# Cross-attention on one core: one constant fill moved ahead of the others, and three edits at the two ends

### What does this kernel compute?

```python
Q = (query @ Wq.T + bq).reshape(B, Sq, 16, 16).transpose(0, 2, 1, 3)
K = (key_value @ Wk.T + bk).reshape(B, Skv, 16, 16).transpose(0, 2, 1, 3)
V = (key_value @ Wv.T + bv).reshape(B, Skv, 16, 16).transpose(0, 2, 1, 3)
attn = softmax(einsum('bhqd,bhkd->bhqk', Q, K) / 4.0, axis=-1)
context = einsum('bhqk,bhkd->bhqd', attn, V).transpose(0, 2, 1, 3).reshape(B, Sq, 256)
x = context @ W_o.T + b_o + query
mu, var = mean(x), mean((x - mu) ** 2)      # over the last axis
out = (x - mu) / sqrt(var + 1e-5) * ln_gamma + ln_beta
```

### Which lines change?

- SP issues the fill of stack 0 alone first, then the load of batch 2, the copies of stack 0 and the load of batch 3, then the three other fills. The issue of the ones no longer stands behind the load of batch 2. TensorE's slot 0 waits for the first fill only, slot 1 for the others.
- In the last batch, scores of odd steps are written to `max_ps`, and a step waits for the exponentials of two steps earlier.
- The last batch is normalised by DVE in place of POOL, with the same four instructions.
- The high parts of batch 0 are made by ACT, the low parts by POOL as before.

```diff
@@ SP
-            slot(FIRST_SLOT, FIRST_SLOT % RING)
             sp.wait_ge(fourth_set, 1)
             sp.wait_ge(ones_set, RING + 2)
...
             sp.wait_ge(ones_in, 32)
-            for r4 in range(RING):
+            def fill_fourth(r4, landed):
                 sp.dma_start(stack[r4][PLACE_ROWS - 1:P:PLACE_ROWS].rearrange("p l a m s -> p l a (m s)").bitcast(F32),
-                             fourth).then_inc(fourth_in, 16)
-            for n in range(FIRST_SLOT + 1, LOOP_FROM):
+                             fourth).then_inc(landed, 16)
+            fill_fourth(0, fourth_first_in)
+            slot(FIRST_SLOT, FIRST_SLOT % RING)
+            slot(FIRST_SLOT + 1, (FIRST_SLOT + 1) % RING)
+            for r4 in range(1, RING):
+                fill_fourth(r4, fourth_in)
+            for n in range(FIRST_SLOT + 2, LOOP_FROM):
                 slot(n, n % RING)
@@ TensorE
+        def scores_of(b, s):
+            return max_ps if isinstance(b, int) and b == B - 1 and s % 2 else score_ps
...
-                wait(pe, exp_done, PAIRS * b + s)
+                dst = scores_of(b, s)
+                if isinstance(b, int) and b == B - 1 and s > 0:
+                    pe.wait_ge(max_done, PAIRS * B)
+                    pe.wait_ge(exp_done, PAIRS * b + s - 1)
+                else:
+                    wait(pe, exp_done, PAIRS * b + s)
...
-            pe.wait_ge(fourth_in, 16 * RING)
+            pe.wait_ge(fourth_first_in, 16)
             slot(0, 0)
             bias_product()
+            pe.wait_ge(fourth_in, 16 * (RING - 1))
@@ ACT
-                                     score_ps[:, :, :, :].rearrange("p e t s -> p (e t s)"),
+                                     scores_of(b, s)[:, :, :, :].rearrange("p e t s -> p (e t s)"),
...
+            for a in range(2):
+                act.wait_ge(xc_in[0] if a else x_first_in, 16)
+                nc.scalar.copy(xc_hi[0][:, a], xc_raw[0][:, a]).then_inc(xc_hi_done, 1)
@@ DVE
+            def normalise_last():
+                b, bp = B - 1, (B - 1) % 2
+                dve.wait_ge(rstd_done, B)
+                dve.wait_ge(stored[bp], 8 * (b - bp))
+                for t in range(KT):
+                    nc.vector.tensor_scalar(normed[bp][:, t, :], z[bp][:, t, :], mean_var[bp][:, t, 0:1],
+                                            rstd[bp][:, t:t + 1], ALU.subtract, ALU.mult).then_inc(norm_done, 1)
+                dve.wait_ge(norm_done, KT * B)
+                nc.vector.tensor_tensor(normed[bp][:, :, :], normed[bp][:, :, :],
+                                        row_params[:, 1, :].unsqueeze(1).broadcast_to([P, KT, D]), ALU.mult).then_inc(gamma_done, 1)
+                dve.wait_ge(gamma_done, B)
+                nc.vector.tensor_tensor(normed[bp][:, :, :], normed[bp][:, :, :],
+                                        row_params[:, 2, :].unsqueeze(1).broadcast_to([P, KT, D]), ALU.add).then_inc(beta_done, 1)
...
+            dve.wait_ge(beta_done, B - 1)
+            normalise_last()
@@ POOL
-                if isinstance(b, int) and b == 0:
-                    pool.wait_ge(xc_in[0] if a else x_first_in, 16)
-                else:
+                if not (isinstance(b, int) and b == 0):
                     pool.wait_ge(xc_in[bp], 16 * (b - bp) + 32 - 16 * (1 - bp))
...
-                nc.gpsimd.tensor_tensor(xc_hi[bp][:, a], xc_raw[bp][:, a],
+                if not (isinstance(b, int) and b == 0):
+                    nc.gpsimd.tensor_tensor(xc_hi[bp][:, a], xc_raw[bp][:, a],
...
+                norm = live(n - 4) and not (isinstance(n, int) and n - 4 == B - 1)
...
-                if live(n - 4):
+                if norm:
                     normalise(n - 4, r4)
```

More of the change, by code:

```diff
@@ L131, in xattn_kernel @@
         weights_split, consts_done, ones_set = sem("weights_split"), sem("consts_done"), sem("ones_set")
-        fourth_set, rows_cleared = sem("fourth_set"), sem("rows_cleared")
+        fourth_set, rows_cleared, fourth_first_in = sem("fourth_set"), sem("rows_cleared"), sem("fourth_first_in")
         bias_prod, bias_out_done = sem("bias_prod"), sem("bias_out_done")
@@ L366, in scores @@
                         rows = slice(HALF * side, HALF * (side + 1))
-                        mm = nc.tensor.matmul(score_ps[:, side, t, :], stack[r4][rows, pl, 1, m, t * P:(t + 1) * P],
+                        mm = nc.tensor.matmul(dst[:, side, t, :], stack[r4][rows, pl, 1, m, t * P:(t + 1) * P],
                                               stack[r4][rows, pl, 0, m, :], start=True, stop=True)
@@ L624, in split_xc @@
                     wait(pool, v_full, b - 1)
-                nc.gpsimd.tensor_tensor(xc_hi[bp][:, a], xc_raw[bp][:, a],
+                if not (isinstance(b, int) and b == 0):
+                    nc.gpsimd.tensor_tensor(xc_hi[bp][:, a], xc_raw[bp][:, a],
                                         one_col[:, :].unsqueeze(2).broadcast_to([P, KT, S]),
-                                        ALU.mult).then_inc(xc_hi_done, 1)
+                                            ALU.mult).then_inc(xc_hi_done, 1)
                 if before_low:
@@ L658, in slot @@
             def slot(n, r4):
+                norm = live(n - 4) and not (isinstance(n, int) and n - 4 == B - 1)
                 later = live(n + 3) and not (isinstance(n, int) and n + 3 < 2)
                 if later:
-                    split_xc(n + 3, (r4 + 3) % 2, 0, (lambda: before_norm(n - 4, r4)) if live(n - 4) else None)
-                elif live(n - 4):
+                    split_xc(n + 3, (r4 + 3) % 2, 0, (lambda: before_norm(n - 4, r4)) if norm else None)
+                elif norm:
                     before_norm(n - 4, r4)
-                if live(n - 4):
+                if norm:
                     normalise(n - 4, r4)
```

### What does the profiler show before the change?

How to read it: one execution, slowest core, us unless ns; L and a number is a source line. 1 busy time by engine, 2 the same in 40 slices (tenths; PEclk the granted TensorE clock), 3 DMA queues, 4 the chain that set the end, 5 groups by cost and what they waited for, 6 DMA issues and landing times.

```text
span 669.1 us, 16763 instructions
## 1 busy us (share of the span) xinstructions
PE 592.1 (88%) x6148; PEld 434.0 (65%) x6148; DVE 502.7 (75%) x779; ACT 424.9 (64%) x705; POOL 348.0 (52%) x295
## 2 busy tenths in 40 slices
PE   3258999999999998999999998999989999997772
PEld 3245677777767776777767776777767777765451
DVE  7146788888878887888878887888868888888722
ACT  1105767777666776777666766777657677776660
POOL 6222335555556666455555666455556655423347
PEclk9759999999999999999999999999989999999997
DMA  6943433344544432444444432345443333233111
GB/s 190 210 164 120 148 120 113 129 131 161 163 162 162 145 133 95 129 146 160 163 162 160 140 128 97 129 157 161 163 161 131 131 135 126 94 129 130 35 34 47
DMA packets 59798, 90.17 MB, mean 135 GB/s; under 512 B 4317, under 2 KB 38237, under 8 KB 59597
## 3 DMA queue, kind: packets, MB, share of 16 engines
q1 hardware_dynamic: 59724, 89.05, 41.1%
HBM read 26.68 MB, written 8.39 MB: 52 GB/s over the span
## 4 chain that ended last, share of the span: by engine, by line
PE 67%; DVE 13%; issue 8%; ACT 6%; SPq 2%; POOL 2%; DMA 1%; POOLq 0%; DVEq 0%; ACTq 0%
PE bank_b L242 15%; PE ctx_ps L341 14%; PE max_ps L355 13%; DVE row_max L504 8%; PE bank_a L242 7%; PE score_ps L367 7%; PE bank_b L321 3%; PE bank_a L308 3%; DVE qk_parts L516 2%; PE bank_c L308 2%; PE bank_a L291 2%; DVE qk_parts L519 2%; ACT neg_max L451 2%; ACT probs L469 2%; ACT qk_parts L444 2%
## 5 line engine op out<-in xcount | busy, mean ns | idle before, releaser
L504 DVE TENSOR_REDUCE row_max<-max_ps 128x4 f32<-128x1024 f32 x256 | 312.7, 1221 | 79.1 <-PE max_ps L355 75.6
L469 ACT ACTIVATE probs<-score_ps 128x1024 f32<-128x1024 f32 x256 | 262.1, 1024 | 120.5 <-PE score_ps L367 115.7
L355 PE MATMUL max_ps<-stack 63*128 63x256 f32 x1024 | 131.1, 335 | 45.4 <-DVE row_max L504 20.6
L625 POOL TENSOR_TENSOR xc_hi<-xc_raw,one_col 128x512 fp32r<-128x512 f32 x62 | 65.1, 1050 | 192.1 <-PE bank_c L242 134.0
L355 PEld LDWEIGHTS max_ps<-stack 63*128 63x128 f32 x1024 | 77.7, 188 | 103.9 <-DVE row_max L504 55.4
L341 PE MATMUL ctx_ps<-probs,v_ones 128*32 128x256 f32 x2048 | 137.6, 386 | 1.6 <-ACT probs L469 1.6
L631 POOL TENSOR_TENSOR xc_lo<-xc_raw,xc_hi 128x512 fp32r<-128x512 f32 x62 | 80.7, 1302 | 67.3 <-ACT rstd L464 64.4
L367 PE MATMUL score_ps<-stack 64*128 64x256 f32 x1024 | 103.6, 280 | 3.9 <-ACT probs L469 3.8
L649 POOL TENSOR_SCALAR normed<-z,mean_var,rstd 128x256 f32<-128x256 f32 x64 | 77.7, 1224 | 53.5 <-ACT rstd L464 53.1
L341 PEld LDWEIGHTS ctx_ps<-probs,v_ones 128*32 128x32 f32 x2048 | 53.5, 109 | 46.6 <-issue 14.0
L367 PEld LDWEIGHTS score_ps<-stack 64*128 64x128 f32 x1024 | 79.5, 187 | 5.8 <-issue 3.3
(11 more groups left out here) (65 smaller groups left out, 1021.3 us busy)
## 6 DMA issues: line engine op xcount, KB each, us to landing
stack<-qk_parts SPq DMA_DIRECT2D x96, 512.0 KB, 4.9
xc_raw<-in_x_t SPq DMA_DIRECT2D x32, 256.0 KB, 4.1
xc_raw<-in_c_t SPq DMA_DIRECT2D x32, 256.0 KB, 4.4
x_in<-in_x SPq DMA_DIRECT2D x32, 256.0 KB, 4.2
out<-normed SPq DMA_DIRECT2D x32, 256.0 KB, 4.3
stack<-probs SPq DMA_DIRECT2D x4, 512.0 KB, 10.0
stack<-neg_max SPq DMA_DIRECT2D x128, 8.0 KB
w_raw<-in_w SPq DMA_DIRECT2D x2, 512.0 KB, 5.5
```

What stands on the lines that cost most here:

```text
L355: mm = nc.tensor.matmul(max_ps[:, side, t, :], stack[r4][rows, pl, 0, m, t * P:(t + 1) * P], stack[r4][rows, pl, 1, m, :], start=True, sto ...
L469: nc.scalar.activation(probs[:, p0:p0 + 2].rearrange("p h t s -> p (h t s)"), score_ps[:, :, :, :].rearrange("p e t s -> p (e t s)"), ACT. ...
L504: nc.vector.tensor_reduce(row_max[m][:, :, :, pl].rearrange("p t e -> p e t"), max_ps[:, :, :, :], AX.X, ALU.max).then_inc(max_done, 1)
L625: nc.gpsimd.tensor_tensor(xc_hi[bp][:, a], xc_raw[bp][:, a], one_col[:, :].unsqueeze(2).broadcast_to([P, KT, S]), ALU.mult).then_inc(xc_hi ...
```

### How fast was the old version?

| | |
|---|---|
| Time, median of 3 | 672.79 us |
| Time of the profiled execution | 670.89 us |
| Its span | 669.1 us |
| Busy: PE, DVE, ACT, POOL | 592.1, 502.7, 424.9, 348.0 us |
| Fills of `stack` from `probs` (`fourth`) | 4 of 512 KB, 10.0 us median from issue to landing |
| Copies of `stack` from `qk_parts` | 96 of 512 KB, 4.9 us median |

### What happened to the run time?

The edit saved 2.4% of the run time.

The changed kernel takes 656.29 us (median of 4 runs, 655.19 to 657.33) against 673.22 us (4 runs, 671.55 to 674.44): ratio 0.9757, 95% interval 0.9732 to 0.9781.

What follows compares the result with a forecast made beforehand. The prediction took the opening to be bound by one DMA queue, SP's, with four fills ahead of stack 0's copies. Its gains of 10 (opening), 1 (last scores) and 3 us (last normalisation) summed to 14 us: 659 us, range 655 to 664.

Steps and rivals of the forecast that it cites:

- one queue bounds the opening, and the copies could be issued near 16.8 us: Opening, SP's DMA queue: with one fill and the batch 2 load ahead, stack 0's copies are issued at about 16.8 us.
- 1.5 MB of copies take 8.7 us, at the 172 GB/s of the whole backlog: Stack 0's copies: 8.7 us at the rate of 3.5 MB in 20.3 us, a gain of 10 us.
- the predicted 26 us: Opening: stack 0's copies land near 26 us, where before they landed at 35.82 us.
- the moved fills just fit before slot 1, near 46 us: Queue from 16.8 us: 5 MB in 29 us, done near 46 us as slot 0 ends, keeping 9 to 10 us.
- way to a slower time that had been feared: Moved fills and stack 1 at half the rate: stack 1 lands near 75 us, time about 687 us; slower given 0.02.
- two PSUM tiles for the last scores save about 1 us: Last batch: 0.52 us of score matmuls hide behind ACT for about three steps, saving about 1 us.
- the last normalisation falls from 5.1 to 2.1 us on VectorE: End of kernel: GpSimd's 2.44 + 1.26 + 1.3 us becomes an estimated 2.1 us on VectorE, 3 us saved.
- the 10 + 1 + 3 of the prediction: Whole kernel: 10 us at the opening, 1 us by last scores, 3 us by last normalisation, 14 us in all.

### Why was the prediction right, and where its sizes were off?

**Main cause.** The time fell because the three 512 KB copies that fill stack 0 landed 12.66 us sooner, at 23.16 us in place of 35.82 us; TensorE's slot 0, and all slots behind it, wait for them. Most of that is the three constant fills that no longer stand ahead in the one SP queue: with these three put back and all else as changed, the copies landed at 32.20 us and the kernel took 664.22 us against 656.29 us. With the new order alone, in the kernel before, they landed at 24.71 us and it took 663.44 us against 673.74 us. The page "DMA: Bandwidth & Descriptors" of the Trainium skill (Queues, rings and completion order) says that each DMA engine takes its descriptors in ring order; by that rule the copies behind the fills have to wait, and the trace agrees: with the three fills put back ahead of them the copies landed 9.04 us later. The kernel with only the last scores undone opens as the changed one does, and its copies landed 1.5 us later (24.65 us against 23.16 us), so the three fills are worth 7.5 to 9 us. The other 3.62 us of the 12.66 us (35.82 to 32.20 us) came with what stayed changed when the fills were put back: a first fill issued at 11.45 us in place of 15.48 us, the load of batch 2 behind the fills and earlier data. Undoing one of these alone moved the landing from 23.16 us by 1.18 us (load of batch 2 ahead of the ones) and, in the kernel with the new order alone, by 1.55 us (batch 0 split without ACT), about as much as that spread, so they are not told apart.

**Step: one queue bounds the opening, and the copies could be issued near 16.8 us. Right.** The data were ready at 16.56 us and the first copy was issued at 16.58 us. The 12.66 us are 0.73 us of earlier data, 6.22 us less of waiting for SP to come to the copies (6.24 us before, 0.02 us now), and 5.71 us less from first issue to landing (12.29 us before, 6.58 us now). ACT's share of the split started TensorE at 9.59 us in place of 11.14 us, 1.55 us, and left 0.73 us at the data, where 1 us and 0.5 us were estimated.

**Step: 1.5 MB of copies take 8.7 us, at the 172 GB/s of the whole backlog. This term was mis-sized.** They took 6.58 us from first issue to landing, and the gain at stack 0 was 12.7 us, not 10 us. Of the 2.84 us by which the copies landed ahead of the predicted 26 us, 2.12 us are this term, 0.2 us the earlier issue, and 0.5 us came of rounding 16.8 + 8.7 us up to 26. The rate mixed fills and copies, and the trace of the kernel before shows them apart (us, busy us of PE, PEld, DVE, ACT, POOL, then granted clock, DMA share, GB/s). The fills were issued from 15.48 to 23.49 us, the copies only behind them:

```profile
20.00:25.00 5.00, 1.01 (x9) 0.81 (x7) 0.91 (x3) 1.07 (x3) 0.48 (x1) 0.93 0.99 180
...
30.00:35.00 5.00, 0.00 (x0) 0.00 (x0) 0.00 (x0) 0.00 (x0) 0.00 (x0) 0.50 0.96 313
```

With the DMA engines about equally busy, the fills ran at 180 GB/s, the copies with a load behind them at 313 GB/s; in the changed kernel the three moved fills ran at 179 GB/s (25 to 30 us). In time it shows too: three fills put back cost 9.04 us of landing, three copies of the same size, with one fill and one load ahead of them, took 6.58 us in all. A mean rate over a backlog of two kinds of transfer was laid on one kind.

**Step: the moved fills just fit before slot 1, near 46 us. Right in direction, with more room.** The DMA engines moved 277 GB/s from 35 to 40 us and 5 GB/s from there to 45 us, and slot 1 began at 43.25 us with no wait for a DMA. The way to a slower time that had been feared, stack 1 landing near 75 us, did not come.

**Step: two PSUM tiles for the last scores save about 1 us. Right.** From the scores of step 3 of the last batch to its last exponentials it took 7.81 us with two tiles, 8.95 us with one put back, and 8.94 us before.

**Step: the last normalisation falls from 5.1 to 2.1 us on VectorE. Right.** It took 5.11 us on GpSimd (661.38 to 666.49 us) and 2.18 us on VectorE (648.54 to 650.72 us): 2.93 us. The multiply and add by 128x512 took 0.69 us in place of 1.28 us on average. "GPSIMD Engine Reference" of the Trainium skill (Engine selection) puts such two-input operations at about twice the time on GpSimd; here the ratio is 1.86. One thing was not foreseen: VectorE waited for GpSimd to end the batch before, so the normalisation began 3.22 us after the residual sum, 0.79 us more than the 2.43 us of before. That wait hangs on a fast last projection: in two other runs of this normalisation, with the load of batch 2 first again and with one score tile again, the last projection ran slowly and the normalisation began 2.43 us after the residual sum, with no wait.

**Not in the sum: TensorE's clock.** Each of the two traces has a short slow spell in the last batch, at different places. The changed kernel lost 1.50 us to its spell, on the scores of steps 0 to 3 (granted clock 0.50 from 622 to 624 us, 0.68 from 624 to 626 us), and won 1.28 us because the last projection, slow before, ran fast (the residual sum stood 13.63 us earlier, the end of the last exponentials 12.35 us). The two nearly cancel, and that is luck: with only the last scores undone, the spell lay on the last projection again (0.50 from 644.3 to 646.8 us). The span's 15.8 us are thus 12.7 at stack 0, 1.1 by the scores and 2.9 by the normalisation, less 0.8 for VectorE's wait and 0.2 for the clock; a slot 0 shorter by 0.5 us and 0.4 us lost between slot 1 and the last batch nearly cancel. Against the 10 + 1 + 3 of the prediction the first term was 2.7 us too small; the other two held, the wait of 0.8 us aside. The remaining 1.1 us to the 16.9 us of the medians lies within the 2 to 3 us by which runs of one kernel differ, and is not assigned.

### What carries over to other kernels?

Look in the opening at what stands in the queue ahead of the first transfer that the main loop waits for: a constant that a later buffer needs can be filled behind it, provided that it is through before that buffer's turn. Price each kind of transfer from its own landing times, or from a stretch in which it alone is moved, not from the mean rate of a backlog. At the end, where engines have run out of other work, an idle PSUM tile and a faster engine give what the chain's rows say, about 1 and 3 us here.

### What did the runs show of the hardware?

- A fill and a copy of 512 KB each, SBUF to SBUF, did not cost the same: three fills ahead delayed the landing by 9.04 us, three copies took 6.58 us in all. In the kernel before the engines moved 180 GB/s at a busy share of 0.99 while the fills ran, and 313 GB/s at 0.96 while the copies and a load did. Why a fill is slower was not tried.
- The same opening is not the same length each time. The kernel with only the last scores undone issues as the changed one does, yet its ones landed later (first fill issued at 12.02 us, not 10.90 us) and its stack 0 at 24.65 us, not 23.16 us. With the load of batch 2 ahead of the ones again, stack 0 landed at 24.34 us; the 1.18 us that this seemed to cost is within that spread.
- Spells of slow clock move between runs and set much of their spread. Four executions of the kernel with the new order alone had spans of 660.2, 660.6, 662.7 and 663.9 us at mean granted clocks of 0.978, 0.976, 0.972 and 0.969. The last projection took 2.94 us at the slower of the two levels (1.2 GHz) in the kernel before and 1.66 us at the faster (2.4 GHz) in the changed one. What starts such a spell is open.
